# Four-layer block stack on one core: the next image turned and normalised during the third layer, sums added ahead of logits, keys fetched ahead of values, side pieces regrouped

## The chip, the cores and the metric

The kernel runs on one core of a Trainium2 chip. The metric is the device time of one execution in microseconds (us), the median of several runs. The core has a matrix engine (TensorE, PE in the profile; PEld is its weight load), a vector engine (VectorE, DVE), a scalar engine (ScalarE, ACT), GpSimd (POOL) and SyncE (SP). Each runs its own instruction list in order. They meet at semaphores: an instruction can wait for a count, and can raise one when it is done. DMAs are issued by SP, ACT and POOL.

## The reference, cut to what matters

Eight images of 56 x 56 x 256 floats go through four layers, each `x = x + layer(_gn(x))`, where `_gn` normalises groups of eight channels over a whole image.

```python
x = x + _L0_conv_ref(_gn(x), ...)   # attention: 49 regions of 64 tokens, each picks 4 regions,
                                    # of 256 scores per query the best 32 are kept; depthwise 3x3 ("lepe")
x = x + _L1_conv_ref(_gn(x), ...)   # two depthwise convs, Sobel, 5 steps of a diffusion update
x = x + _L2_conv_ref(_gn(x), ...)   # attention: 64 windows of 49 tokens, each picks 4 windows,
                                    # keys and values scaled by a gate; depthwise 3x3 per window
x = x + _L3_conv_ref(_gn(x), w)     # full 3x3 convolution, 256 to 256 channels, weights of sign only
```

The "third layer" is the second attention, `L2`. In the code, projection, output and attention come in two kinds: `l = 0` or `attend0` for the first attention, `l = 1` or `attend2` for the second. Norms are numbered 0 to 3 by their layer.

## The kernel before, in words

Each engine has one list, with a loop over the eight images in it. Per image the lists go through the same stages: turn the image (56 transposes on PE from `tok_in`, evacuated by ACT and DVE into `x_new`, with statistics by DVE), norm 0, projection 0, attention 0, output 0, norm 1, layer 1, norm 2, projection 1, attention 2, output 1 (the output of the third layer), norm 3. The fourth layer of an image runs as side work (`pe_tile`) inside attention 0 of the next one, and for the last image at the end.

A norm (`dve_gn`, L1358) is a chain over engines: DVE sums the statistics, PE spreads them over a group (`pe_gn`, L575), DVE and ACT make scale and shift, and then DVE and ACT each normalise one half of the image into `xnp` (L1396, L987). For norm 3 only the scale is kept, in `gc`.

Between two images SP waits for the end of attention 2, issues seven loads of the next image (L1982), and then PE (L2028), ACT (L2053) and DVE (L2094, L2099) turn it, all after output 1 and norm 3.

Attention 2 handles 32 pairs of windows, here numbered u = 0 to 31. The lists in its loop are:

- SP (`sp_gather2`): per u one query gather and six key gathers, four pairs ahead. POOL (`pool_gather2`) gathers six value blocks.
- PE (`lap` in `pe_attend2`): score(u+2) L870, values(u-1) L908, back(u-2) L917 (turning the result), turn(u) L894 (turning the weights).
- ACT: exp(u) L1042, two key gathers L1069, turned(u-2) L1046 (evacuates the turned weights), summed(u-3) L1061 (evacuates the values' sum), two value gathers L1077.
- DVE: logits(u) L1512 to L1516, add(u-4) L1542 (adds the turned result into `att`), weights(u) L1520 and L1523.

values(u) waits for turned(u); back(u) waits for summed(u); add(u) waits for back(u); exp(u) waits for logits(u). PE's banks 6 and 7 belong to back(u) for even and odd u.

Attention 0 handles 49 regions. DVE does eight rounds of MAX8 and MATCH_REPLACE8 for each of four tiles of a region (L1584, L1588); ACT the exponentials; PE scores, turns, values and the side pieces (`aside`): either one row of the depthwise convolution (`lepe`, L695) or one tile of the fourth layer (`pe_tile`, L966), each cut in six. In a region three of the six go ahead of the first turn and three between the turns.

## Time and the profile before

| | us |
|---|---|
| median of 3 runs | 13437.48 (13433.64 to 13444.06) |
| the profiled execution | 13428.11 |
| its span, first to last instruction | 13426.4 |
| PE busy | 11266.7 (84%) |
| DVE busy | 9711.3 (72%) |
| ACT busy | 5358.4 (40%) |
| POOL busy | 4458.6 (33%) |

No engine is busy all the time, and the busiest one changes from stage to stage. So the whole-span shares say little here. The stages have to be read one by one, each for the wait that ends last in it. One image takes about an eighth of the span.

### The profile page before, as it was taken

To read this page: it belongs to the slowest core of one execution; us is meant where nothing else is said; L and a number is where in the kernel's file an instruction comes from. 1 tells how busy PE (TensorE), PEld (TensorE's weight loads), DVE (VectorE), ACT (ScalarE), POOL (GpSimd) and SP (SyncE) were. 2 spreads that over 40 slices of the span, in tenths; PEclk is the share of its full clock that TensorE was granted. 3 is DMA by queue.
4 is the path that set the end of the run, shared out by engine and by line. 5 is a ranking of instruction groups with operands and counts; after the bars stand their busy time and mean duration, and the time that the engine had idled before them with its cause. 6 is when DMAs were issued, how large, how long until landed. Compare 5 with 4: busy or idle time off the path is not lost. (4 is left out here: it accounts for less than half of the span.)

```text
span 13426.4 us, 285997 instructions
## 1 busy us (share of the span) xinstructions
PE 11266.7 (84%) x84552; PEld 7389.4 (55%) x84552; DVE 9711.3 (72%) x27618; ACT 5358.4 (40%) x14853; POOL 4458.6 (33%) x5472
## 2 busy tenths in 40 slices
PE   6889788897888878888788887889878898788978
PEld 3655446554565545655456554565546555465546
DVE  4988469884697847977479774897649976498851
ACT  3642246423463235632356222562226522365222
POOL 1225322353223432234322433224332243322532
PEclk8989889898898988989899998989988899898998
DMA  3110421004210052100522005210051101411022
GB/s 84 54 33 1 107 84 55 26 1 126 73 55 20 1 134 71 54 14 7 134 69 63 1 21 134 62 56 1 31 135 57 50 1 43 131 54 44 1 67 69
DMA packets 1125689, 746.73 MB, mean 56 GB/s; under 512 B 584307, under 2 KB 1069891, under 8 KB 1120451
## 3 DMA queue, kind: packets, MB, share of 16 engines
q1 hardware_dynamic: 937714, 574.36, 15.4%
q10 hardware_dynamic: 137680, 80.36, 2.1%
q0 software_dynamic: 49152, 77.26, 2.0%
q8 instruction: 659, 10.80, 0.3%
q14 instruction: 484, 3.96, 0.1%
HBM read 522.58 MB, written 208.75 MB: 54 GB/s over the span
## 5 line engine op out<-in xcount | busy, mean ns | idle before, releaser
L1588 DVE MATCH_REPLACE8 scratch<-scratch 128x256 f32<-128x256 f32 x6272 | 2493.4, 408 | 0.0
L1584 DVE MAX8 scratch<-scratch 128x8 f32<-128x256 f32 x6272 | 2182.7, 410 | 341.5 <-ACT scratch L1173 338.6
L1802 POOL TENSOR_TENSOR scratch<-scratch 128x256 f32<-128x256 f32 x1568 | 1140.4, 727 | 3264.6 <-ACT scratch L1181 3264.6
L1746 DVE TENSOR_TENSOR scratch<-scratch,bank 128x2240 f32<-128x2240 f32 x448 | 1112.5, 2483 | 287.9 <-ACT scratch L1308 152.0
L966 PE MATMUL bank<-w3s,xnp 128*120 128x256 bf16 x9072 | 1129.9, 275 | 155.1 <-ACT diag_g L1145 58.9
L966 PEld LDWEIGHTS bank<-w3s,xnp 128*120 128x120 bf16 x9072 | 986.5, 136 | 295.7 <-issue 295.7
L668 PE MATMUL bank<-mat,scratch 128*128 128x128 f32 x3136 | 712.4, 312 | 443.5 <-POOL scratch L1802 429.2
L1185 ACT ACTIVATE scratch<-bank 128x256 f32<-128x256 f32 x1568 | 595.5, 380 | 1137.9 <-PE bank L668 1087.4
L546 POOL DMA_DIRECT2D xnp<-v_dram x1536 | 796.8, 519 | 721.1 <-PE bank L908 327.5
L695 PE MATMUL bank<-vpad,diag 128*128 128x448 f32 x2016 | 996.9, 631 | 22.7 <-ACT att L1193 15.9
L1308 ACT ACTIVATE scratch<-bank 128x448 f32<-128x448 f32 x336 | 182.6, 543 | 1842.3 <-PE bank L833 1842.3
L1435 DVE TENSOR_SCALAR scratch<-bank,bias 128x392 f32<-128x392 f32 (+1 forms) x360 | 223.6, 650 | 919.5 <-PE bank L635 529.5
L675 PE MATMUL bank<-scratch 128*64 128x32 f32 x12544 | 739.5, 242 | 148.7 <-ACT scratch L1185 121.1
L821 PE MATMUL bank<-scratch,mat 128*128 128x448 f32 x1120 | 555.0, 578 | 356.6 <-DVE scratch L1746 288.0
L675 PEld LDWEIGHTS bank<-scratch 128*64 128x64 f32 x12544 | 562.0, 152 | 527.9 <-issue 298.9
L1180 ACT ACTIVATE scratch<-scratch 128x256 f32<-128x256 f32 x1568 | 780.8, 498 | 0.0
L1181 ACT ACTIVATE scratch<-scratch 128x256 f32<-128x256 f32 x1568 | 779.9, 497 | 0.0
L1179 ACT ACTIVATE scratch<-scratch 128x32 f32<-128x32 f32 x1568 | 498.6, 318 | 560.8 <-issue 244.6
L668 PEld LDWEIGHTS bank<-mat,scratch 128*128 128x128 f32 x3136 | 366.2, 150 | 642.8 <-POOL scratch L1802 265.7
L635 PE MATMUL bank<-xnp,w0t 128*128 (+1 forms) x1344 | 620.5, 613 | 52.9 <-ACT xnp L987 40.7
L1739 DVE TENSOR_TENSOR scratch<-scratch,xnp 128x1120 f32<-128x1120 f32 x224 | 425.0, 1936 | 324.0 <-ACT scratch L1312 324.0
L1899 POOL TENSOR_TENSOR scratch<-scratch,att 128x448 f32<-128x448 f32 x336 | 412.7, 1228 | 737.4 <-ACT scratch L1308 716.8
(251 smaller groups left out, 24018.8 us busy)
## 6 DMA issues: line engine op xcount, KB each, us to landing
scratch<-k_dram SPq DMA_DIRECT2D x1568, 64.0 KB, 1.9
scratch<-v_dram SPq DMA_DIRECT2D x1568, 64.0 KB, 2.1
xnp<-v_dram POOLq DMA_DIRECT2D x1536, 49.0 KB, 2.6
scratch<-k_dram SPq DMA_DIRECT2D x768, 49.0 KB, 2.5
diag_g<-k_dram SPq DMA_DIRECT2D x768, 49.0 KB, 2.5
scratch<-in_x SPq DMA_DIRECT2D x63, 448.0 KB, 8.0
res_dram<-att SPq DMA_DIRECT2D x16, 1568.0 KB, 6.9
q_dram<-scratch SPq DMA_DIRECT2D x56, 448.0 KB, 2.5
```

What stands on the lines that cost most here:

```text
L546: pool.dma_start(v2g[TOK2 * (t % 2):TOK2 * (t % 2) + TOK2, s, i, t // 2], v2_dram[bass.ds(ids[i * TOPK + t], 1)].rearrange("r t c -> (r t) ...
L635: mm = pe.matmul(bank[:, m, 0:n], lhsT=weight(l, q, kind, a), rhs=region_view(xnp[:, q, 1:H + 1, 1:W + 1], l, i), start=q == 0, stop=q == 1)
L668: t = pe.transpose(bank[:, 4, c * P:(c + 1) * P], ee[:, j, c * P:(c + 1) * P], ident)
L675: m = pe.matmul(bank[64 * a:64 * a + 64, 5 + s, j * HD:(j + 1) * HD], lhsT=pt[:, j % 2, c, a * 64:a * 64 + 64], rhs=vg[:, v, c, a * P + 32 ...
L695: m = pe.matmul(bank[:, 7, 0:BLK[0]], lhsT=diag[:, t, a, :], rhs=region_view(VP0[:, a, t // 3:t // 3 + H, t % 3:t % 3 + W], 0, row), start ...
L966: m = pe.matmul(o, lhsT=x, rhs=w3s[:, t, q, :], start=n == 0, stop=n == 6 * TAPS - 1)
L1180: act.activation(er[:, j, :], rem[:, s, j, :], ACT.Exp, bias=nmax[:, s, j:j + 1])
L1181: act.activation(ee[:, j, :], sc_sb[:, s, j, :], ACT.Exp, bias=nmax[:, s, j:j + 1]).then_inc(exped.sem, 1)
L1584: dve.max(best[:, s, j, 8 * k:8 * k + 8], src[:, j]).then_inc(step, 1)
L1588: dve.match_replace(rem[:, s, j], best[:, s, j, 8 * k:8 * k + 8], src[:, j], REMOVED).then_inc(step, 1)
L1746: m = dve.tensor_tensor(prod[p], coef[p], bank[:, p, 0:A1].unsqueeze(1).to_broadcast([P, TERMS, A1]), ALU.mult)
L1802: pool.tensor_tensor(ee[:, j, :], ee[:, j, :], er[:, j, :], ALU.subtract).then_inc(kept.sem, 1)
```

## The change

The next image is no longer turned between two images but in seven pieces during attention 2. SP loads one piece (448 KB) after every four gathers, into two slots in the free end of `xnp`. PE transposes the first half of a piece after turn(4n+1) and the second after turn(4n+2), into banks 6 and 7. ACT and DVE evacuate them at the fourth pair of their lap into `x_new`, which now lies in `vpad`. Norm 0 follows at the end of attention 2: its scale is made before the last add, and POOL alone normalises both halves. The sums of norm 3 move into projection 0 of the next image.

In attention 2 DVE's order changes: for the third and fourth pair of a lap add(u-4) comes ahead of logits(u). In attention 0 SP fetches the keys of the first two regions ahead of their values, PE scores both ahead of the second lepe row, and a side piece is cut as two ahead of the turns and one after each of the four turns. The two tables of layer 1 (`dve_diag`) are made before the last norms of attention 0 and not after them.

```diff
@@ pe_attend0: region
-                    for k in range(3):
+                    for k in range(2):
                         aside(k)
                 for j in range(TILES):
                     turn(r, j)
-                    if j < 3 and aside:
-                        aside(3 + j)
+                    if aside:
+                        aside(2 + j)
...
-            for k in range(PIECES):
-                lepe(1, 0, 1, k)
             pe.wait_ge(*kq_in[1].at(img, 80))
             for j in range(TILES):
                 score(1, 1, j)
+            for k in range(PIECES):
+                lepe(1, 0, 1, k)
@@ sp_gather0
-            for r in range(VS):
-                gather(r, r % 2, r, r >= 2, False)
+            for r in range(2):
+                gather(r, r % 2, r, False, False, values=False)
+            sp.wait_ge(*v_out[0].at(img, 16 * R0))
+            for r in range(2):
+                rows(r, r)
+            for r in range(2, VS):
+                gather(r, r % 2, r, True, False)
@@ sp_gather2: after each four gathers
+        def sp_load(sp, img, g, slot):
+            sp.wait_ge(*x_in.at(img, 16 * g))
+            sp.wait_ge(*x_turned.at(img, 2 * g - 2))
+            sp.dma_start(tok_in[0:TOK, slot], x[img % B, bass.ds(8 * g, 8)]...).then_inc(x_in.sem, 16)
@@ pe_attend2
+            def turn_x(g, slot, q, u):
+                if q == 0:
+                    pe.wait_ge(*x_in.at(img + 1, 16 * g + 16))
+                pe.wait_ge(*out2_evac.at(img, u + 1))
+                pe_turn_x(pe, 6 + q, tok_in[:, slot], q)
...
                     if not (first and v < 2):
+                        if not first and v == 2:
+                            pe.wait_ge(*x_evac_a.at(img + 1, n))
+                        if not first and v == 3:
+                            pe.wait_ge(*x_evac_v.at(img + 1, n))
                         back(u - 2, s)
                     turn(u, s)
+                    if not first and v in (1, 2):
+                        turn_x(n - 1, slot, v - 1, u - 3)
...
             back(NP2 - 2, 0)
+            pe_gn(pe, img, 0)
             back(NP2 - 1, 1)
@@ act_attend2: lap
                     turned(u - 2, s)
+                    if k == 3:
+                        act_evac_x(act, img + 1, n - 1, 6)
                     summed(u - 3, (k - 3) % 2)
@@ dve_attend2
-            with dve.Fori(1, NP2 // 2 - 1) as n:
-                for s in range(2):
-                    logits(2 * n + 2 + s, s)
-                    add(2 * n + s - 2, s)
-                    weights(2 * n + 2 + s, s)
-            for u in range(NP2 - 4, NP2):
+            def lap(n):
+                for k in range(KS):
+                    if k >= 2:
+                        add(KS * n + k - KS, k % 2)
+                    logits(KS * n + k, k % 2)
+                    if k < 2:
+                        add(KS * n + k - KS, k % 2)
+                    weights(KS * n + k, k % 2)
+                    if k == 3:
+                        dve_evac_x(dve, img + 1, n - 1, 7)
+            with dve.Fori(1, NP2 // KS - 1) as n:
+                lap(n)
+            lap(NP2 // KS - 1)
+            dve_gn_sums(dve, CHUNKS)
+            for u in range(NP2 - 4, NP2 - 1):
                 add(u, u % 2)
+            dve_gn_scale(dve, img, 0)
+            add(NP2 - 1, 1)
@@ new: DVE's evacuation of one piece, POOL's normalising
+        def dve_evac_x(dve, img, g, b):
+            dve.wait_ge(*x_turned.at(img, 2 * g + 2))
+            dve.tensor_copy(x_new[:, 1, bass.ds(g * CHUNK, CHUNK)], bank[:, b, 0:CHUNK]).then_inc(x_evac_v.sem, 1)
+            dve.wait_ge(*x_evac_a.at(img, g + 1))
+            dve.drain()
             for q in range(2):
+                dve.bn_stats(stats[:, q, bass.ds(g, 1), :]..., x_new[:, q, bass.ds(g * CHUNK, CHUNK)])
+        def pool_norm(pool, img, k):
+            pool.wait_ge(*gn_coef.at(img, k))
+            for q in range(2):
+                m = pool.tensor_scalar(xnp[:, q, 1:H + 1, 1:W + 1], x_new[:, q, :]..., gm[:, 3:4], gm[:, 4:5], ALU.mult, ALU.add)
+            m.then_inc(xn_p.sem, 1)
@@ pe_project, act_project, dve_project of layer 0: norm 3 of the image before
+            if l == 0:
+                pe_gn(pe, img, 3)            # after routing(); ACT: act_gn after queries(0)
+                dve_gn_sums(dve, R2)         # ahead of evacuate(0); dve_gn_scale after idx_found
@@ dve_attend0, end
             norm(REG0 - 2, 1)
+            dve.wait_ge(*side_mm.at(img, JOBS))
+            dve.wait_ge(*y_out[1].at(img, 32 * SLOTS[1]))
+            dve_diag(dve, 1, g_w)
+            dve_diag(dve, 2, g1_w, diag_g1)
             invert(REG0 - 1, 0)
             norm(REG0 - 1, 0)
@@ the loop over the images
-                sp_spill(sp, img)            # at its start; now at its end, for img + 1
...
-                pe_gn(pe, img, 0)            # and the turning of the image ahead of it, on PE, ACT, DVE
+                pe.wait_ge(*xn_p.at(img, 0))
...
-                pe_gn(pe, img, 3)            # at its end; now once behind the loop, for the last image
```

The first image is loaded and turned ahead of the loop as before, and then normalised by POOL. In the last image the first one is loaded and turned once more, and not used.

## Rows read from the trace of the kernel before

**Rows 1.** Windows: us, busy by engine (count), PE clock, DMA share, GB/s.

```profile
1730.00:1758.00 28.00, 9.87 (x61) 9.53 (x62) 18.09 (x48) 7.22 (x10) 8.84 (x2) 0.64 0.28 117
1864.00:2481.00 617.00, 523.59 (x4884) 375.59 (x4884) 582.72 (x2498) 386.89 (x1283) 168.79 (x221) 0.90 0.20 58
3193.00:3341.00 148.00, 105.99 (x657) 58.89 (x640) 66.38 (x232) 42.47 (x136) 87.10 (x168) 0.78 0.71 172
```

**Rows 2.** Timeline of DVE, first to second image: start, us, line, idle before.

```profile
1728.89 0.57 DVE L1636 BATCH_NORM_STATS2 stats<-res  x1 [0.22 <-issue]
...
1738.34 0.62 DVE L2094 COPY att<-bank 128x448 f32<-128x448 f32 x1 [4.93 <-PE bank L2028]
...
1740.12 0.60 DVE L2094 COPY att<-bank 128x448 f32<-128x448 f32 x1
...
1757.74 6.75 DVE L1412 TENSOR_REDUCE scratch<-xnp 128x392 f32<-128x3136 f32 x2 [1.16 <-ACT xnp L987]
...
1770.18 0.68 DVE L1435 TENSOR_SCALAR scratch<-bank,bias 128x448 f32<-128x448 f32 x1 [2.06 <-PE bank L635]
```

**Rows 3.** Timeline of PE in the same stretch.

```profile
1703.10 23.03 PE L773 MATMUL bank<-att,p2s 128*128 x64 [1.14 <-DVE att L1542]
...
1736.54 8.59 PE L2028 MATMUL bank<-mat,scratch 112*128 112x112 f32 x56 [5.26 <-issue]
...
1757.74 12.30 PE L635 MATMUL bank<-xnp,w0t 128*128 128x448 f32 x24 [5.08 <-ACT xnp L987]
...
1774.58 2.70 PE L635 MATMUL bank<-xnp,w0t 128*128 x4 [1.52 <-DVEq L1450]
```

**Rows 4.** Timeline of POOL in the same stretch.

```profile
1768.32 1.15 POOL L1795 COPY vpad<-scratch 128x448 f32 x2 [25.89 <-DVE scratch L1435]
```

**Rows 5.** The page's costliest groups, two of DVE in layer 1.

```profile
L1746 DVE TENSOR_TENSOR scratch<-scratch,bank 128x2240 f32<-128x2240 f32 x448 | 1112.5, 2483 | 287.9 <-ACT scratch L1308 152.0
...
L1739 DVE TENSOR_TENSOR scratch<-scratch,xnp 128x1120 f32<-128x1120 f32 x224 | 425.0, 1936 | 324.0 <-ACT scratch L1312 324.0
```

**Rows 6.** Timeline of ACT in attention 2 of the second image.

```profile
3252.76 0.46 ACT L1042 ACTIVATE scratch<-scratch 128x196 f32<-128x196 f32 x1 [1.68 <-PE bank L908]
...
3257.14 0.46 ACT L1042 ACTIVATE scratch<-scratch 128x196 f32<-128x196 f32 x1 [1.64 <-PE bank L908]
...
3259.20 0.38 ACT L1046 ACTIVATE scratch<-bank 98x256 f32<-98x256 f32 x1 [1.51 <-issue]
```

**Rows 7.** Instructions of L1042 (exp) in 3230 to 3301.

```profile
L1042 ACT ACTIVATE scratch<-scratch x16: 457/459/460, 3230.4 to 3297.2; 128x196 f32<-128x196 f32 x16
```

**Rows 8.** Timeline of DVE around the rows 6.

```profile
3254.28 0.36 DVE L1512 TENSOR_TENSOR scratch<-bank,scratch 128x196 f32<-128x196 f32 x1 [0.27 <-issue]
...
3255.15 0.15 DVE L1516 TENSOR_SCALAR scratch<-scratch 128x1 f32<-128x1 f32 x1
3257.45 0.55 DVE L1542 SCALAR_TENSOR_TENSOR att<-bank,small,att 128x98 f32 x2 [2.14 <-PE bank L917]
...
3262.64 0.54 DVE L1542 SCALAR_TENSOR_TENSOR att<-bank,small,att 128x98 f32 x2 [2.21 <-PE bank L917]
```

**Rows 9.** Timeline of PE around the rows 6.

```profile
3259.88 1.97 PE L908 MATMUL bank<-xnp,scratch 98*64 98x256 f32 x8 [0.66 <-ACT scratch L1061]
3261.78 0.69 PE L917 MATMUL bank<-mat,scratch 128*128 128x128 f32 x2
3262.27 0.63 PE L894 MATMUL bank<-mat,scratch 128*98 128x128 f32 x2
```

**Rows 10.** Timeline of PE in attention 0, tenth region.

```profile
2010.67 6.69 PE L695 MATMUL bank<-vpad,diag 128*128 128x448 f32 x12
```

**Rows 11.** Timeline of DVE: twelfth region of attention 0, then output 0.

```profile
2021.70 1.41 DVE L1584 MAX8 scratch<-scratch 128x8 f32<-128x256 f32 x4 [4.07 <-ACT scratch L1173]
...
2491.19 0.63 DVE L1634 TENSOR_TENSOR res<-res,scratch 128x448 f32 x1 [0.69 <-ACT scratch L1260]
```

**Rows 12.** Timeline of SP at the end of attention 2.

```profile
1703.16 5.88 SPq L1982 DMA_DIRECT2D scratch<-in_x  x7
```

More of the change, by code:

```diff
@@ L121, in dram, with stage @@
             return nc.dram_tensor(name, shape, dt, kind="Internal").ap()
[L123 to L124 removed]
+        def stage(name, per, credit=0, base=0):
+            stages.append(Stage(ctx.enter_context(nc.semaphore(name)), per, credit, base))
             return stages[-1]
@@ L332, in build_blocks @@
         zeroed = stage("zeroed", 0)
-        x_in = [stage(f"x_in{g}", 16) for g in range(CHUNKS)]
+        x_in = stage("x_in", 16 * CHUNKS)
         x_turned = stage("x_turned", 2 * CHUNKS)
@@ L493, in sp_gather0, with gather @@
         def sp_gather0(sp, img):
-            def gather(r, s, v, wait, wait_v):
+            def gather(r, s, v, wait, wait_v, values=True):
                 ids = numbers(SP, r * TOPK, TOPK, REG0)
@@ L503, in gather, with rows @@
                     sp.wait_ge(*pv_done.at(img, r - VS + 1))
+                    sp.sem_inc(passed, 1)
+                for t in range(TOPK if values else 0):
+                    sp.dma_start(vg[64 * (t % 2):64 * (t % 2) + 64, v, t // 2], v_dram[bass.ds(ids[t], 1)].rearrange("r t c -> (r t) c")).then_inc(v_in[v].sem, 16)
+            def rows(r, v):
+                ids = numbers(SP, r * TOPK, TOPK, REG0)
                 for t in range(TOPK):
@@ L533, in sp_gather2 @@
                 gather(s, s, False)
-            with sp.Fori(1, NP2 // KS) as n:
-                for s in range(KS):
-                    gather(KS * n + s, s, True)
+            sp_load(sp, img + 1, 0, 0)
+            for s in range(KS):
+                gather(KS + s, s, True)
+            sp_load(sp, img + 1, 1, 1)
+            with sp.Fori(1, NP2 // KS // 2 - 1) as n:
+                for i in range(XS):
+                    for s in range(KS):
+                        gather(2 * KS * n + KS * i + s, s, True)
+                    sp_load(sp, img + 1, 2 * n + i, i)
+            for s in range(KS):
+                gather(NP2 - 2 * KS + s, s, True)
+            sp_load(sp, img + 1, CHUNKS - 1, 0)
+            for s in range(KS):
+                gather(NP2 - KS + s, s, True)
         def pool_gather2(pool, img):
@@ L611, in routing, with turn @@
                 pe.sem_inc(passed, 1)
-            def turn(i, u):
+            def turn(i, u, early=True):
                 if u == 0:
                     pe.wait_ge(*qkv_evac_v[l].at(img, 3 * i + 2))
+                if l == 0 and u == 1 and early:
+                    pe.wait_ge(*gn_var.at(img, NORMS[3]))
+                    pe.sem_inc(passed, 1)
                 pe.wait_ge(*vtk_evac[l].at(img, 4 * i + u - 1))
@@ L947, in pe_attend2 @@
             lap(0, first=True)
-            with pe.Fori(1, NP2 // VS - 1) as n:
-                lap(n)
+            with pe.Fori(0, NP2 // VS // 2 - 1) as n:
+                for i in range(XS):
+                    lap(2 * n + 1 + i, slot=i)
             lap(NP2 // VS - 1, last=True)
@@ L1781, in dve_layer1 @@
             dve.drain().then_inc(res_done.sem, 1)
+        def pool_norm(pool, img, k):
+            pool.wait_ge(*gn_coef.at(img, k))
+            pool.sem_inc(passed, 1)
+            for q in range(2):
+                m = pool.tensor_scalar(xnp[:, q, 1:H + 1, 1:W + 1], x_new[:, q, :].rearrange("p (y x) -> p y x", x=W), gm[:, 3:4], gm[:, 4:5], ALU.mult, ALU.add)
+            m.then_inc(xn_p.sem, 1)
         def pool_project(pool, img, l):
```

235 lines of the change are left out of this document (132 added, 103 removed).

## The prediction

> **What bounds the kernel now.** I read the stages of one image first, because no engine is busy throughout, and then, in each stage that the change touches, the timelines of the engines side by side. Three stages matter. Times are those of the first and second image; the other images repeat them.
>
> Between two images little runs: of 28 us PE is busy for 9.87 and its clock is at 0.64 of full [rows 1]. Output 1 ends on DVE at 1729.46 (1728.89 + 0.57) [rows 2]. Then come norm 3, the turning (PE from 1736.54) and norm 0, until projection 0 starts at 1757.74 and its second row at 1774.58 [rows 3]. This is a plain gap, there seven times.
>
> Attention 0 is bound by DVE: 582.72 of 617 us busy [rows 1]. What DVE still waits there is some 4 us in each of five laps of eight regions, as before the twelfth region [rows 11].
>
> Attention 2 has no full engine: of 148 us PE is busy for 105.99, DVE for 66.38, ACT for 42.47 [rows 1]. It moves at one pair per 4.45 us ((3297.2 - 3230.4) / 15) [rows 7]. ACT's list, with its DMA issues between the activations, takes 4.38 us for a pair (3252.76 to 3257.14) [rows 6] and is the tightest ring in the middle of the stage. POOL's and SP's gathers run nearly as tight, and SP's decide the last few pairs. DVE has slack by the busy count, so everything hangs on whether its new waits lie inside that slack or on the ring.
>
> **Part 1, the gap.** After the change PE goes from output 1 (ending 1703.10 + 23.03 = 1726.1) straight into projection 0 and has its 12.30 us done by 1738.4, if `xnp` is ready [rows 3]. DVE starts the pooling sums at 1729.46, not at 1757.74 [rows 2]. From there to the second projection row the chain took 16.84 us (1774.58 - 1757.74) [rows 3]. It loses the wait of 2.06 for PE [rows 2] and gains about 1.4 for the sums of norm 3 (an estimate). So the second row starts at 1745.6, and the gain is 29.0 us. The scale of norm 3 (PE, ACT and DVE together some 3 us) falls behind the routing, where DVE next waits for PE for longer than that: nothing. Cover gone, it would be 3 us each time.
>
> POOL's normalising shows no row of its kind. Its nearest row is the copy of 128 x 448, 0.575 us each (1.15 / 2) [rows 4]. At that rate 3136 elements take 4.0 us and both halves 8.1; at half that rate 16. It can start with the scale, about when output 1 starts, and PE asks for its result 23 us later: hidden at both ends, and it costs nothing of itself. But DVE's adds of output 1 read two SBUF tensors while POOL runs. Such an instruction of DVE in layer 1, beside POOL work, took 1936 ns for 1120 elements, 1.73 ns an element, where one that reads a PSUM bank instead took 2483 ns for 2240, 1.11 ns [rows 5]. So the first adds are slowed. The first would start some 3 us after PE (an estimate: two groups of matmuls and one evacuation) and meets the second half of POOL's work; I charge 1.5 us, between 0 and 5. Net 27.5 us, seven times: **-193 us** (-168 to -203).
>
> The Trainium skill, page "SBUF — State Buffer", section "SBUF: two separate sides", has a sharper rule that speaks against this step: the pair of ports which VectorE and GpSimd share is locked for a whole instruction, so that a VectorE instruction with two SBUF inputs waits until the GpSimd one ends. By that rule the first add waits for the whole second half, about 4.1 us instead of 1.5, or 18 us more in all; the trace's slower elements point the same way.
>
> At the start, image 0 is normalised by POOL alone, on the path: +5 us (0 to 13).
>
> **Part 2, attention 0.** The lepe piece ahead of the first turn is 12 matmuls in 6.69 us, 0.56 each [rows 10]. ACT waits for that turn, the copies of the scores for region r+2 are queued behind it on ACT, and DVE waits for them. The regrouping takes one tap, two matmuls, from ahead of the first turn: 1.1 us. The piece that now follows the last turn falls into PE's wait for ACT. Two lepe regions in a row delay the same copy, so 2.2 of the 4.07 us [rows 11] should go. Five laps: -11 us (0 to -19). In the tile regions DVE does not wait: nothing. Of the start: DVE's first region waits for the first keys alone, and the index chain sets these. Score 1 goes ahead of 18 matmuls and is early, but nobody waits for it. The second lepe row now waits for the second keys, and ACT's first pieces for the fourth layer are queued behind it: +1.5 us (0 to 3, an estimate from one gather's issue). The value gathers that are moved behind the second keys are used much later: nothing.
>
> The two tables of layer 1 now run while DVE waits for the last region. Output 0's first add then starts as soon as ACT's first evacuation is there, which was waited for 0.69 us after the tables' end [rows 11] but only because DVE was late: I take -1.3 us (0 to -2). Together -10.8 us an image, eight times: **-86 us** (-160 to +16).
>
> **Part 3, attention 2, DVE's order.** This is the step that decides. In the rows, ACT's exp at 3257.14 is exp(14); the adds at 3257.45 and 3262.64 are add(10) and add(11). add(u-4) can't start before back(u-4), which PE runs behind values(u-3), which waits for turned(u-3), which stands on ACT behind exp(u-1). The rows show this chain: exp(14) at 3257.14, turned(12) at 3259.20 [rows 6], values(12) at 3259.88 for 1.97, back(11) at 3261.78 [rows 9], add(11) at 3262.64 [rows 8]: 5.50 us. One pair earlier, with PE faster, exp(13) at 3252.76 [rows 6] to add(10) at 3257.45 [rows 8] is 4.69. Today this harms nobody, as logits(u) goes first. With add(u-4) ahead, exp(u) comes after the add (0.55), the logits (3254.28 to 3255.30, 1.02) [rows 8] and two handovers (0.2, an estimate). So exp(u-1) to exp(u) is 5.1 + 1.77 = 6.8 us where it was 4.45: +2.4 for the third and fourth pair of a lap. It is a ring of true waits; no slack of DVE can shorten it. Six laps of two such pairs: 12 x 2.4 = 28.8 us. In the last lap ACT has no key gathers and its chain is shorter: +1.4.
>
> **Part 4, attention 2, the piece turned.** DVE's evacuation stands ahead of logits(4n+4). It waits for PE's second transposes, behind turn(4n+2), which PE reaches only after values(4n+1), which waits for turned(4n+1), behind exp(4n+3) on ACT. By the same rows: exp to the turn two pairs back is 5.13 us (3257.14 to 3262.27) [rows 6, 9], some 4.7 with PE faster half of the time; the turn 0.5; four transposes 0.61 (8.59 / 56 x 4) and their handover, together 1.2 (eight took 1.80 until DVE's first copy, 1736.54 to 1738.34) [rows 2, 3]; copy and statistics 1.78 (copy to copy) [rows 2]; logits and handover 1.12. That is 9.3 us from exp(4n+3) to exp(4n+4) against 4.45: +4.9, between six pairs of laps: 29.4 us. ACT's own copy of a piece (0.55) and PE's transposes lie beside that. SP's load costs 0.84 us of issue (5.88 / 7) [rows 12], six times ahead of gathers; once the ring is 6.7 us or more per pair on average, SP waits for PE and this is covered. If the ring stayed at 4.45 it would cost its 5 us.
>
> At the end the sums (1.4), the last piece's evacuation and the scale ahead of the last add, which all of output 1 waits for, cost +4.2 us. Per image 28.8 + 1.4 + 29.4 + 4.2 = 63.8 us, eight times: **+510 us**. With the faster steps (exp to add 4.4) it is 46 an image, +370; with all steps as the slow ones, 76, +610. PE has less to do per us then, and its clock, 0.78 here and 0.64 in the gap [rows 1], is the likelier to be low: so I don't take less than the middle.
>
> **Sum.** -193 + 5 - 86 + 510 = +236 us. Against the profiled execution's 13428.1 (span 13426.4 and 1.7 around it) that is 13664. The median of the runs is 9.4 us higher, which gives 13673 us. Own range, with the ends not all met at once: 13530 to 13820.
>
> **The rivals.**
> - *DVE's slack hides both waits* and the change does what it seems made for. DVE is busy for only 45% of attention 2 [rows 1]. Then attention 2 pays SP's loads (5 us, since SP decides its last pairs) and the end (4.2), 74 us in all: -193 + 5 - 86 + 74 = -200, 13238 us. Against it stands the ring, which is made of waits in the program and not of busy time. This is the case on the other side. It decides if exp(u) can start less than 4.45 us after exp(u-1) with the add between them, and the rows give 6.4 at best.
> - *Only the order costs*: if DVE reaches its evacuation so late that the transposes are done, part 4 is about 1 us of work a lap. Per image 28.8 + 1.4 + 6 + 4.2 = 40.4, in all 323: +49, 13487 us.
> - *The port rule above holds in full, and POOL is at half the copy's rate*: the first adds stand for up to 8 us more at each output: +60, 13733 us.
> - *The gap isn't closed*, as projection 0 still waits for POOL: 13 to 29 us stay, up to +193: 13866 us. POOL would have to need 23 us for what its copies do in 8.
>
> **How the numbers follow.** Forecast 0.66; slack hides all 0.14; order alone 0.10; port rule 0.06; gap stays 0.04. The range 13470 to 13820 holds the forecast's own range, the order alone and the port rule, and leaves out the first rival and the last. A measurement of this kernel can't tell 0.2% (27 us) from no change. Faster: 0.15, the first rival and little of the second. Same: 0.04. Slower: 0.81.
>
> **What would show it.** Right: exp (L1042's successor) steps of about 4.4, 6.8, 6.8 and 9.3 us in a lap; attention 2 some 60 us longer from its first score to output 1; DVE idle ahead of its add and ahead of its copy of a piece, both released by PE; PE's clock there below 0.78. Projection 0 within 2 us of output 1's last matmul, and the gap's 28 us gone; five waits of DVE in attention 0 at about 2 us. Wrong, if the steps of exp stay equal at about 4.5 us, or if PE waits for `xnp` after output 1. The forecast falls with the first.

## The result, and the profile after

| | before | after |
|---|---|---|
| median | 13439.33 (13433.64 to 13444.06) | 13597.52 (13592.77 to 13607.34) |
| profiled execution | 13428.11 | 13607.34 |
| its span | 13426.4 | 13604.6 |

The changed kernel is slower by 158 us, a ratio of 1.0119 with an interval of 1.0101 to 1.0136. The spans differ by 178 us. The profiled execution of before lies 11 us below the median of its kind and that of after 10 us above, which makes the 20 us between the two differences. Stages below are compared by the two traces, so they have to add up to 178.

Window of the changed kernel over the 32 pairs of attention 2 in the second image, with the columns of [rows 1]:

```profile
3227.00:3411.00 184.00, 117.78 (x640) 68.37 (x640) 67.67 (x229) 38.77 (x128) 87.08 (x168) 0.69 0.63 151
```

DVE is busy for 67.67 us of 184 in the pairs, and PE's clock there is 0.69, where [rows 1] had 0.78. The two traces name the ends of this stage by the exps, 32 of the second image in the kernel before:

```profile
L1042 ACT ACTIVATE scratch<-scratch x32: 457/458/460, 3200.2 to 3331.1; 128x196 f32<-128x196 f32 x32
```

and in the changed kernel, with what ACT waited for ahead of all its exps of eight images (us, times):

```profile
L1114 ACT ACTIVATE scratch<-scratch x32: 457/458/461, 3226.9 to 3410.5; 128x196 f32<-128x196 f32 x32
...
  DVE scratch L1615: 763.2, 201
```

So the pairs take 183.6 us (3410.5 - 3226.9) where they took 130.9. L1615 is the end of the logits. The same view of the kernel before has 165.0 us in 87 waits for it. The logits became the last to arrive. The other images agree: over all eight the pairs take 183.4 us in the mean where they took 130.9.

A lap of ACT in the timeline of the changed kernel, four steps:

```profile
3293.77 0.46 ACT L1114 ACTIVATE scratch<-scratch 128x196 f32<-128x196 f32 x1 [4.95 <-DVE scratch L1615]
...
3298.20 0.46 ACT L1114 ACTIVATE scratch<-scratch 128x196 f32<-128x196 f32 x1 [1.69 <-issue]
...
3304.21 0.46 ACT L1114 ACTIVATE scratch<-scratch 128x196 f32<-128x196 f32 x1 [3.24 <-DVE scratch L1615]
...
3310.65 0.46 ACT L1114 ACTIVATE scratch<-scratch 128x196 f32<-128x196 f32 x1 [3.76 <-DVE scratch L1615]
...
3319.49 0.46 ACT L1114 ACTIVATE scratch<-scratch 128x196 f32<-128x196 f32 x1 [5.70 <-DVE scratch L1615]
```

The steps are 4.43, 6.01, 6.44 and 8.84 us, the last one into the next lap. Over all images and the laps with a piece, the means are 4.4, 6.3, 6.7 and 9.05 us, where the kernel before has 4.4, 4.4, 4.3 and 4.8. DVE in the same stretch stands ahead of its adds (L1641) and its copy of a piece (L1487), and PE is the releaser each time, as the prediction asked:

```profile
3302.70 0.55 DVE L1641 SCALAR_TENSOR_TENSOR att<-bank,small,att 128x98 f32 x2 [2.30 <-PE bank L963]
...
3309.14 0.55 DVE L1641 SCALAR_TENSOR_TENSOR att<-bank,small,att 128x98 f32 x2 [3.69 <-PE bank L963]
...
3316.42 0.62 DVE L1487 COPY vpad<-bank 128x448 f32 x1 [4.52 <-PE bank L617]
```

Between the images, the rows of POOL, PE and DVE that answer to [rows 2, 3]:

```profile
1764.58 5.90 POOL L1904 TENSOR_SCALAR xnp<-vpad,gm 128x3136 f32<-128x3136 f32 x2 [15.80 <-DVEq L1466]
...
1765.70 4.94 PE L819 MATMUL bank<-att,p2s 128*128 x7 [3.40 <-DVE att L1641]
...
1792.33 11.87 PE L679 MATMUL bank<-xnp,w0t 128*128 128x448 f32 x24 [2.45 <-issue]
...
1811.57 3.35 PE L679 MATMUL bank<-xnp,w0t 128*128 x4
```

```profile
1769.58 1.31 DVE L1749 TENSOR_TENSOR res<-res,scratch 128x392 f32 x1 [4.61 <-ACT scratch L1332]
...
1791.77 0.57 DVE L1751 BATCH_NORM_STATS2 stats<-res  x1 [0.22 <-issue]
1796.26 6.75 DVE L1507 TENSOR_REDUCE scratch<-xnp 128x392 f32<-128x3136 f32 x2 [3.92 <-issue]
```

PE goes from output 1 into projection 0 with no wait for `xnp`, which POOL had at 1770.48. The two idle times ahead of the projection that nothing releases, 2.45 us on PE and 3.92 on DVE, come at all seven boundaries (2.24 to 2.94 and 3.66 to 4.24 us). From the end of output 1 to the second projection row it is 19.2 us (1811.57 - 1792.34), where it was 45.1 (1774.58 - 1729.46) [rows 2, 3].

In attention 0, DVE's waits and the end of the stage (compare [rows 11]):

```profile
1931.83 1.41 DVE L1695 MAX8 scratch<-scratch 128x8 f32<-128x256 f32 x4 [6.38 <-ACT scratch L1244]
...
2054.00 1.41 DVE L1695 MAX8 scratch<-scratch 128x8 f32<-128x256 f32 x4 [0.80 <-ACT scratch L1244]
...
2497.31 5.12 DVE L1498 TENSOR_SCALAR diag<-mat,g_w 128x128 f32<-128x128 f32 x18
2502.55 4.49 DVE L1498 TENSOR_SCALAR diag_g<-mat,g_w 128x128 f32<-128x128 f32 x18
...
2507.37 0.29 DVE L1716 TENSOR_TENSOR scratch<-bank,scratch 128x128 f32<-128x128 f32 x1
2514.14 0.63 DVE L1749 TENSOR_TENSOR res<-res,scratch 128x448 f32 x1 [6.48 <-ACT scratch L1332]
```

The wait of 4.07 us, with twelve regions done, is 0.80 us now. The whole of MAX8 is shorter, but the last two rows come later than forecast.

### The profile page after: what moved, and what is told of

Its sections match the earlier page's. It is cut to its first block and busy times, and to the rows that moved or that the text cites. A ratio compares the mean times of both kernels' runs of the same rounds, so it can differ in the third digit from the quotient of the medians.

```text
span 13604.6 us, 286610 instructions
## 1 busy us (share of the span) xinstructions
PE 11274.2 (83%) x84612; PEld 7398.0 (54%) x84612; DVE 9703.9 (71%) x27657; ACT 5335.7 (39%) x14854; POOL 4470.4 (33%) x5522
## 5 line engine op out<-in xcount | busy, mean ns | idle before, releaser
L1029 PE MATMUL bank<-w3s,xnp 128*120 128x256 bf16 x9072 | 1165.1, 275 | 205.2 <-ACT diag_g L1219 85.4
L741 PE MATMUL bank<-vpad,diag 128*128 128x448 f32 x2016 | 965.7, 606 | 31.0 <-ACT att L1264 24.8
L954 PE MATMUL bank<-xnp,scratch 98*64 98x256 f32 x2048 | 404.3, 530 | 554.3 <-ACT scratch L1133 419.7
L721 PE MATMUL bank<-scratch 128*64 128x32 f32 x12544 | 683.7, 240 | 76.2 <-ACT scratch L1256 75.2
```

The costliest lines, as they stand in the source:

```text
L721: m = pe.matmul(bank[64 * a:64 * a + 64, 5 + s, j * HD:(j + 1) * HD], lhsT=pt[:, j % 2, c, a * 64:a * 64 + 64], rhs=vg[:, v, c, a * P + 32 ...
L741: m = pe.matmul(bank[:, 7, 0:BLK[0]], lhsT=diag[:, t, a, :], rhs=region_view(VP0[:, a, t // 3:t // 3 + H, t % 3:t % 3 + W], 0, row), start ...
L1029: m = pe.matmul(o, lhsT=x, rhs=w3s[:, t, q, :], start=n == 0, stop=n == 6 * TAPS - 1)
```

## The experiments

### One wait at a time in attention 2

The first run gives back one of DVE's two new orders, the second the other, the third both, and the fourth puts the first of them alone into the kernel before.

```diff
@@ e1_logits_first
-                    if k >= 2:
-                        add(KS * n + k - KS, k % 2)
                     logits(KS * n + k, k % 2)
-                    if k < 2:
-                        add(KS * n + k - KS, k % 2)
+                    add(KS * n + k - KS, k % 2)
                     weights(KS * n + k, k % 2)
```

> The changed kernel with one edit: in attention 2 DVE does logits(u) ahead of add(u-4) for all four pairs of a lap again; the turning of the next image stays. Theory 1 (the order closes a ring exp, turned, values, back, add, logits, exp): the steps of exp to the third and fourth pair fall from 6.3 and 6.6 us to about 4.4, the step to the first pair of a lap stays at 9.1. Six laps of 4.1 us and about 1 in the last: 26 us an image, 8 x 26 = 208 us less than the changed kernel, 13390 us. Theory 2 (attention 2 is longer because of the added work on PE, DVE and ACT and PE's lower clock, and the order costs nothing): all steps stay as they are, 13598 us.

Measured: 13343.81 us, 0.9935 of before (0.9918 to 0.9951), 254 us less than the changed kernel, where 208 were expected. The third and fourth steps are back at 4.4 and 4.3 us. The step to the first pair did not stay either: it fell from 9.05 to 8.4 us in the mean, which is about half of the difference; the rest is in the last lap.

```diff
@@ e2_copy_later
                     logits(KS * n + k, k % 2)
+                    if k == 0 and evac:
+                        dve_evac_x(dve, img + 1, n - 2, 7)
...
                     weights(KS * n + k, k % 2)
-                    if k == 3:
-                        dve_evac_x(dve, img + 1, n - 1, 7)
```

> The changed kernel with one edit: DVE's copy and statistics of a piece are moved from behind weights(4n+3) to behind logits(4n+4), one place later; the same work is done. Theory 1 (the wait for PE's second transposes stands ahead of logits(4n+4), so the exps wait for it): the step to the first pair of a lap falls from 9.1 us to about 5.3 (4.4, and 1.8 us of copy and statistics ahead of weights, of which the exp's 1.0 us lies beside it), six times 3.8 = 23 us an image, 183 us in all: 13415 us; the third and fourth steps stay at 6.3 and 6.6. Theory 2 (what costs is the work itself, and PE, which holds score and values back behind its transposes): the step stays near 9, 13598 us.

Measured: 13465.21 us, 1.0019 (1.001 to 1.0029), 132 us less than the changed kernel, where 183 were expected. The step to the first pair fell further than expected, from 9.05 to 4.9 us in the mean, but part of the wait moved with the copy: the next step rose from 4.4 to 5.6 us.

> The changed kernel with both edits, logits first for all pairs and the copy of a piece behind logits(4n+4). Theory 1, if the two waits are separate rings: the gains add, 208 + 183 = 391 us less, 13207 us, and steps of about 4.4 us with one of 5.3 in a lap. If the rings share their time (the copy's wait grows when the pairs get shorter), the step to the first pair stays above 6 and the time is 13300 or more. Theory 2 (work and clock): 13598 us.

Measured: 13202.1 us, 0.9829 (0.9812 to 0.9845), 395 us less than the changed kernel. The two single gains add up to 386 us, so the waits are two separate rings. That the total comes so near to the 391 expected is in part luck, as one term was 46 us too low and the other 51 too high.

```diff
@@ e4_before_adds_first (to the kernel before)
-                for s in range(2):
-                    logits(2 * n + 2 + s, s)
-                    add(2 * n + s - 2, s)
-                    weights(2 * n + 2 + s, s)
+                for k in range(KS):
+                    if k >= 2:
+                        add(KS * n + k - KS, k % 2)
+                    logits(KS * n + k, k % 2)
+                    if k < 2:
+                        add(KS * n + k - KS, k % 2)
+                    weights(KS * n + k, k % 2)
```

> The kernel before with one edit: add(u-4) ahead of logits(u) for the third and fourth pair of a lap, and nothing of the turning. Theory 1: two steps of exp in each of six laps are about 6.5 us instead of 4.4, +25 us an image and 1.4 in the last lap, 8 x 26 = +210 us: 13650 us. Theory 2 (DVE has slack, busy for 45% of the stage): 13440 us.

Measured: 13649.47 us, 1.016 (1.0143 to 1.0177), 214 us more than before.

The exps of the second image, and ACT's idle time until the logits over all eight images (us, times), in e1:

```profile
L1114 ACT ACTIVATE scratch<-scratch x32: 457/459/461, 3188.7 to 3339.3; 128x196 f32<-128x196 f32 x32
...
  DVE scratch L1615: 373.5, 128
```

in e2:

```profile
L1114 ACT ACTIVATE scratch<-scratch x32: 457/458/461, 3208.0 to 3376.6; 128x196 f32<-128x196 f32 x32
...
  DVE scratch L1615: 615.2, 188
```

in e3:

```profile
L1114 ACT ACTIVATE scratch<-scratch x32: 457/458/462, 3171.7 to 3303.9; 128x196 f32<-128x196 f32 x32
...
  DVE scratch L1615: 247.2, 129
```

and in e4:

```profile
L1042 ACT ACTIVATE scratch<-scratch x32: 457/458/460, 3232.1 to 3390.4; 128x196 f32<-128x196 f32 x32
...
  DVE scratch L1516: 481.7, 158
```

The pairs take 150.6 us in e1, 168.6 in e2, 132.2 in e3 and 158.3 in e4, against 183.6 and 130.9. Each order is a ring of its own: the one costs 27.4 us in the kernel before (158.3 - 130.9) and 33.0 in the changed one (183.6 - 150.6), the other 15.0 (183.6 - 168.6) to 18.4 (150.6 - 132.2). In the mean of the eight images the first costs 25.3 and 33.0 us, the second 16.9 and 16.5. All of the turning's work is still in e3, beside DVE with 68.5 of 134 us busy, and costs 1.3 us there, 3.0 in the mean of the eight images. So the busy-time rival falls. PE's lower clock is no cause of its own either: with the waits gone it is back by itself. While it was low it made PE's part of the rings longer (eight matmuls of values take 1.98 us in some steps and 1.08 in others), and how much of the rings' price that is, no run separates.

```profile
3171.00:3305.00 134.00, 99.17 (x640) 59.55 (x640) 68.52 (x233) 39.42 (x129) 84.87 (x163) 0.80 0.89 205
```

That is the window of e3 over the pairs of the second image: clock 0.80, where the changed kernel has 0.69.

### What is left in a lap

In e3 two steps of a lap are still longer (5.3 and 4.7 us in the mean) than the other two (4.4 and 4.3). Not all of that is new: in the kernel before the first of them already took 4.8 us and the second 4.4, so some 0.8 us a lap is left. Two runs looked for the cause.

```diff
@@ e10_stats_later (to e3)
                     if k == 0 and evac:
-                        dve_evac_x(dve, img + 1, n - 2, 7)
+                        dve_copy_x(dve, img + 1, n - 2, 7)
                     add(KS * n + k - KS, k % 2)
                     weights(KS * n + k, k % 2)
+                    if k == 0 and evac:
+                        dve_stats_x(dve, img + 1, n - 2)
```

> The version with logits first and the copy behind logits(4n+4), and with one edit more: the two statistics of a piece go behind weights(4n+4) instead of behind the copy. Theory 1 (what is left of a lap's longer steps, 5.3 and 4.7 us where the others are 4.4, is the statistics' 1.15 us ahead of weights): the second step falls to 4.4 and the first by up to 0.5, 3 to 5 us an image, about 13170 us. Theory 2 (what is left comes from PE's eight transposes of a piece, which stand ahead of score and values): the steps stay, 13202 us.

Measured: 13213.2 us, 0.9831 (0.9814 to 0.9847), and 132.3 us for the exps of the second image (3179.2 to 3311.5). Nothing is gained: DVE's statistics are not on the ring.

```diff
@@ e12_quarter_loads (to e3)
-            sp.dma_start(tok_in[0:TOK, slot], x[img % B, bass.ds(8 * g, 8)]...)
+            sp.dma_start(tok_in[0:TOK, slot, 0:1], x[img % B, bass.ds(8 * g, 2)]...)
```

> The version with logits first and the copy behind logits(4n+4), 13202 us, but SP loads only a quarter of each piece (two of its eight rows, 112 KB instead of 448 KB; the rest of the slot keeps old data, so from the second image on the images computed are others; the instructions are the same in number and order). Theory 1 (what is left of a lap's longer steps, 5.3 and 4.8 us, is the key gathers landing late behind 448 KB on the same DMA engines: PE's score waits for them 0.9 to 1.2 us there, 4.8 us in the second image): these waits fall below 1.5 us an image and the 32 exps span 128 to 130 us instead of 132.2; 8 x 3 = 24 us less, 13178 us. Theory 2 (it is SP's issue of the load, ahead of the next gathers, and PE's eight transposes, which both stay): the waits and the span stay, 13202 us.

This kernel leaves out three quarters of every image from the second on, so its output is not that of the reference; only its times are of use.

Measured: 13199.2 us, 0.9826 (0.981 to 0.9842), and 133.2 us for the exps (3177.6 to 3310.8). The size of the load is not it either. In all images together PE's score waits 40.2 us for keys with the small loads (23.6 + 16.6) and 39.3 with the full ones (30.8 + 8.5). What both have is PE's eight transposes of a piece and SP's list, here e12's timeline of SP across a load:

```profile
3226.75 2.95 SPq L545 DMA_DIRECT2D diag_g<-k_dram  x6
3230.35 0.34 SPq L589 DMA_DIRECT2D xnp<-in_x  x1
3232.20 0.38 SPq L542 DMA_DIRECT2D scratch<-q_dram  x1
...
3236.76 0.38 SPq L542 DMA_DIRECT2D scratch<-q_dram  x1
```

From gather to gather it is 4.56 us without a load (3232.20 to 3236.76) and 6.02 with one between (3226.18 to 3232.20, the former from the row ahead of these). Over all laps of e12 the medians are 4.54 and 5.66 us, and in e3, with the full loads, the same. So one DMA of 0.34 us costs about 1.1 us, on a list that has none to spare: in e3 SP waits for others for only 0.2 us in the 134. That fits what is left of a lap, but no run took the load off SP, and none took the eight transposes off PE. So SP's list is a likely cause and not a shown one.

### Attention 0 and output 0

```diff
@@ e7_before_pieces (to the kernel before)
-                    for k in range(3):
+                    for k in range(2):
                         aside(k)
...
-                    if j < 3 and aside:
-                        aside(3 + j)
+                    if aside:
+                        aside(2 + j)
```

> The kernel before with one edit: a side piece's six parts go two ahead of the first turn and one behind each of the four turns of a region. Theory 1 (this makes the whole gain of attention 0): DVE's waits ahead of every eighth region, 3.8 to 4.9 us, fall to 1.0 to 1.4, and the four-row stretch of MAX8 is 594 us long instead of 607: -13 us an image, 13334 us. Theory 2 (the prediction's size, only 2.2 us of each wait go): -11 us an image, 13350 us. Theory 3 (the gain of the changed kernel comes from the start of the attention, keys first and the score ahead of the second row): less than 5 us an image, 13400 us or more.

Measured: 13327.68 us, 0.9922 (0.9906 to 0.9939), 110 us less than before. First and last MAX8 of the second image, in e7:

```profile
L1584 DVE MAX8 scratch<-scratch x784: 387/411/453, 1857.5 to 2446.9; 128x8 f32<-128x256 f32 x196
```

and in the kernel before:

```profile
L1584 DVE MAX8 scratch<-scratch x784: 383/408/432, 1864.2 to 2470.8; 128x8 f32<-128x256 f32 x196
```

589.4 us against 606.6 (the other images of e7 lie between 591 and 592): 15 to 17 us. The single waits of DVE of 3.8 to 4.5 us fall to 1.4 or less, and one of 1.5 us goes as a whole. The changed kernel has 593.2 (1901.4 to 2494.6, the same view), so something in it gives 2 to 4 us back.

```diff
@@ e9_start_undone (to the changed kernel)
-            for r in range(2):
-                gather(r, r % 2, r, False, False, values=False)
...
+            for r in range(VS):
+                gather(r, r % 2, r, r >= 2, False)
@@ PE: lepe(1, 0, 1, k) ahead of score(1, 1, j) again; ACT: its evacuation ahead of the copies
```

> The changed kernel with the start of attention 0 as it was: keys and values of each region fetched together, all of it behind the values' write, and the second row of the depthwise convolution ahead of score 1. Theory 1 (the new start delays the third region, since ACT's first pieces of the fourth layer and the copy stand behind the second row): the stretch of MAX8 falls from 593.9 us to 591.5, as it was where the kernel before got the regrouped pieces alone, and the wait ahead of the first MAX8 rises by 0.6 us (17.2 against 16.6): -1.8 us an image, 13593 us. Theory 2 (the start costs nothing, and the 2.4 us come from elsewhere): 593.9 and 13607 us.

Measured: 13561.43 us in one run. DVE's wait ahead of its third region:

```profile
1915.80 1.41 DVE L1691 MAX8 scratch<-scratch 128x8 f32<-128x256 f32 x4 [4.91 <-ACT scratch L1240]
```

The changed kernel has 6.38 ahead of the third region and 1.41 ahead of the fourth, e9 4.91 and none: 2.9 us an image, against some 0.6 that the new start saves ahead of the first MAX8 (15.8 against 16.40). Of the 46 us between the two profiled runs this is about 20 (by the whole stretch of MAX8, 26). Most of the rest lies in attention 2, 15.5 us over the eight images, where single images differ by some us, and it isn't explained.

```diff
@@ e5_tables_back (to the changed kernel)
-            dve_diag(dve, 1, g_w)
-            dve_diag(dve, 2, g1_w, diag_g1)
             invert(REG0 - 1, 0)
             norm(REG0 - 1, 0)
+            dve_diag(dve, 1, g_w)
+            dve_diag(dve, 2, g1_w, diag_g1)
```

> The changed kernel with the two tables of layer 1 made behind the last norm of attention 0 again. Theory 1 (the move cost time: the tables take 9.6 us beside POOL's work where they took 7.2, so the last norm is late by 1.0 us, and PE, idle before it, starts output 0 at a lower clock): from the last MAX8 group to the end of output 0 it is about 2 us shorter, 39.8 us as in the kernel before where the changed kernel has 41.9, 17 us in all: 13581 us. Theory 2 (the prediction: the move gains 1.3 us an image, and the 2 us more come from something else): the stage is 43 us, 13608 us.

Measured: 13613.19 us in one run, and 41.5 us from the last MAX8 group to the end of output 0. Both theories fall: the norm is early again and the tables take 3.6 us each, yet only 0.4 us come back. The rows of e5 show why, in output 0:

```profile
2499.52 3.60 DVE L1498 TENSOR_SCALAR diag<-mat,g_w 128x128 f32<-128x128 f32 x18
...
2514.33 0.63 DVE L1749 TENSOR_TENSOR res<-res,scratch 128x448 f32 x1 [0.22 <-issue]
...
2517.40 0.63 DVE L1749 TENSOR_TENSOR res<-res,scratch 128x448 f32 x1 [0.22 <-issue]
```

A turn of DVE's loop over seven rows takes 3.07 us (2517.40 - 2514.33) with an idle 0.22 at its start, and it is the same in the changed kernel. In the kernel before the same turn has no such idle time (2494.05 to 2496.88, 2.83 us):

```profile
2494.05 0.62 DVE L1634 TENSOR_TENSOR res<-res,scratch 128x448 f32 x1
...
2496.88 0.63 DVE L1634 TENSOR_TENSOR res<-res,scratch 128x448 f32 x1
```

Seven turns make 1.7 us, and in e5 it is ACT that waits for DVE there. The instructions of the loop are the same, and nothing releases the idle time. That it comes from where the loop lies in DVE's list is a guess. In the changed kernel itself ACT and PE pace output 0 at 1.50 us an evacuation. By its rows the end comes 2 us late in two parts: the last norm is 1.0 us late, and ACT's second evacuation comes 2.76 us behind its first where it was 1.75, while PE's clock is lower (0.53 in its first 7 us, 0.73 before). No run shows what the stage would take with the tables behind the norm and the loop at 2.83 us a turn.

### Between two images

```diff
@@ e6_norm_twice (to the changed kernel)
+            for q in (0, 1):
+                pool.tensor_scalar(xnp[:, q, 1:H + 1, 1:W + 1], x_new[:, q, :]..., gm[:, 3:4], gm[:, 4:5], ALU.mult, ALU.add)
+            pool.drain()
             for q in range(2):
                 m = pool.tensor_scalar(xnp[:, q, 1:H + 1, 1:W + 1], x_new[:, q, :]..., gm[:, 3:4], gm[:, 4:5], ALU.mult, ALU.add)
```

> The changed kernel, but POOL normalises both halves twice, one pass behind the other, with the same result. POOL is then busy from 1764.6 to about 1776.5 in the second boundary where it ended at 1770.5. Theory 1 (DVE's add with two SBUF inputs stands until POOL's instruction ends): the first add takes 1.3 us as before, and one or two more take 2 us and above; output 1 is 2 to 4 us longer. Theory 2 (both only get slower while they run side by side): four or five adds take 0.8 to 1.0 us instead of 0.57, and output 1 is as long as it was or up to 1 us longer. In both the projection starts within 0.5 us of output 1's end, since PE asks for xnp only at about 1789.9; were POOL's work on the path, PE would wait 5.9 us more seven times. The first image pays 5.9 us in any case. 13604 us by theory 2, 13625 by theory 1.

Measured: 13668.87 us in one run. POOL and DVE in the second boundary:

```profile
1770.04 5.90 POOL L1904 TENSOR_SCALAR xnp<-vpad,gm 128x3136 f32<-128x3136 f32 x2 [11.68 <-DVEq L1466]
1782.51 6.21 POOL L1907 TENSOR_SCALAR xnp<-vpad,gm 128x3136 f32<-128x3136 f32 x2 [6.57 <-issue]
```

```profile
1782.92 2.96 DVE L1749 TENSOR_TENSOR res<-res,scratch 128x392 f32 x1
1786.10 0.57 DVE L1751 BATCH_NORM_STATS2 stats<-res  x1 [0.22 <-issue]
1786.73 2.40 DVE L1749 TENSOR_TENSOR res<-res,scratch 128x392 f32 x1
```

The second pass began 6.57 us later than I had reckoned, in the middle of output 1, and so met DVE's adds all the better. Two adds of 0.57 us stand for 2.96 and 2.40 and end as POOL's two instructions end (1785.88 and 1789.13, against some 1785.5 and 1788.7). The statistics between them, with one SBUF input, take their 0.57. Output 1 is 4 us longer. All eight images show it: each has two adds of 2.4 to 3.1 us, and every one of them ends 0.4 us behind an instruction of POOL. It goes the other way too: POOL's second instruction of that pass, which begins while such an add is still under way, took 3.26 us in the second image and as much in the others, where it takes 2.95 alone. This is a stop for a whole instruction, not a sharing. The Trainium skill's rule, page "SBUF — State Buffer", section "SBUF: two separate sides", says just this, and the trace agrees. In the changed kernel the same stop costs 0.74 us (1.31 - 0.57), as POOL is all but done when the first add comes. The total, 13669 us, is 61 above the changed kernel's profiled run, more than either theory had. The gaps between the images and the start of the first image account for some 30 of it. Another 33 lie between output 0 and attention 2, 4.1 us an image, which the edit doesn't touch, and they stay open.

```diff
@@ e8_loops_moved (to the changed kernel)
-            with dve.Fori(0, B) as img:
-                dve_project(dve, img, 0)
...
-                dve_output(dve, img, 1)
+            dve_image(0)
+            with dve.Fori(1, B) as img:
+                dve_output(dve, img - 1, 1)
+                dve_image(img)
+            dve_output(dve, B - 1, 1)
@@ the same for PE
```

> The changed kernel with the loops over the images of PE and DVE turned: the first image up to attention 2 stands ahead of the loop, and each turn of the loop begins with output 1 of the image before. So the jump back of both engines lies where both wait for one another (DVE waits 4.61 us, PE 3.40 us there), and not ahead of projection 0. Theory 1 (the 3.92 us in which DVE, and the 2.45 us in which PE waits for nothing in the records, are the jump back to the start of the loop): both are below 0.5 us ahead of projection 0, the second projection row comes 2.5 to 3.5 us earlier after output 1, and 7 x 3 = 21 us go: 13580 us. Theory 2 (the waits belong to the work there, a semaphore or the pooling's first access): they stay, 13600 us.

Measured: 13598.71 us in one run. Ahead of projection 0 DVE's idle time is 0.32 us and PE has none. The second projection row, and DVE's first pooling:

```profile
1796.70 3.35 PE L679 MATMUL bank<-xnp,w0t 128*128 x4
```

```profile
1781.38 6.75 DVE L1507 TENSOR_REDUCE scratch<-xnp 128x392 f32<-128x3136 f32 x2 [0.32 <-issue]
```

From the end of output 1 to the second row it is 15.6 us (1796.70 - 1781.07, the last statistics' end), where the changed kernel needs 19.2. At the other six boundaries DVE's idle time is 0.30 to 0.32 us as well. So the 3.92 and the 2.45 us belong to the jump back of a long loop. But the total is the same within what single runs differ by: some 3.6 us are gained behind output 1 in the mean, and some 2 us more stand between the last exp and output 1, where the jump lies now. Whether these are a part of it that the wait doesn't cover stays open.

### The edits together

e10 with the edits of e5 and e9 (none of the three is shown to gain by itself), and for the first image:

```diff
-            pe.wait_ge(*x_in.at(0, 16 * CHUNKS))
             for g in range(CHUNKS):
+                if g < NF:
+                    pe.wait_ge(x_first[g], 16 if g < NF - 1 else 16 * (CHUNKS - NF + 1))
```

> The version before with four edits more than the changed kernel's order: logits first, the copy behind logits(4n+4) with its statistics behind weights, the start of attention 0 and the place of the tables as they were, and PE turning the first image's pieces as their loads land (the first three by themselves, the other four together). From the single runs: -1.8 and -0.4 us an image for the start and the tables, 17 us in all, and some 7 us at the start of the first image, where PE now waits for all seven loads until 108.05 instead of 97.06. 24 us below the version with the statistics later: about 13150 us; if nothing of it adds, 13175 us.

Measured: 13184.17 us, 0.9808 (0.9792 to 0.9824). It is 255 us faster than the kernel before and 413 faster than the changed one. The first projection starts at 128.3 us instead of 132.6, 4.3 us earlier, where 7 were expected: the last four pieces, which have one wait together, hold PE's transposes until 109.02. The interval overlaps that of e3, so against e3 only a gain of some 20 us is likely, not shown. Its stretch of MAX8 is 590.3 us in the mean where e3 has 593.6, which is what e9 gave in attention 0.

## Why the forecast was right, and where not

Forecast 13673 us, measured 13597.5: slower, for the reason given, by less. By the spans, 178 us against 236.

**Part 1, the gap.** Forecast -27.5 us seven times. Output 1's end to the second row gained 25.9 (45.1 - 19.2), and output 1 is 0.3 us longer (26.6 against 26.4): -25.6. The step that failed is the length of the chain behind output 1. I took the 16.84 us of before and set no price on the jump back of the loop, 3.92 us on DVE and 2.45 on PE. Before, it had lain under the waits for the turning. So projection 0 came 2.45 us behind output 1 and not within the 2 that were named as a sign. The estimate for POOL was 8.1 us and it took 5.90, so the contention cost 0.74 where I had 1.5. The port rule in full, which would have charged 4.1, was right as a mechanism (e6) and wrong only in that POOL was still working.

**The start.** Forecast +5, measured +13.1 (119.46 to 132.59). POOL's norm took 2.9 us more than DVE's and ACT's (5.90 against 3.01). The other 10 us I had not seen in the diff: PE now waits for all seven loads ahead of the first transpose, at 108.05 us where it had begun at 97.06. The rows of the kernel before, of the changed one and of e11, in this order:

```profile
97.06 1.77 PE L2028 MATMUL bank<-mat,scratch 112*128 112x112 f32 x8 [38.17 <-DMA scratch<-in_x]
```

```profile
108.05 8.50 PE L617 MATMUL bank<-mat,scratch 112*128 112x112 f32 x56 [48.67 <-DMA scratch<-in_x]
```

```profile
109.02 5.77 PE L615 MATMUL bank<-mat,scratch 112*128 112x112 f32 x32 [5.38 <-DMA scratch<-in_x]
```

**Part 2, attention 0.** Forecast -10.8 us, measured about -11, but no term of it is right, so the agreement is luck. The side pieces give 15.5 (e7) and not 11, as 2.4 us or more of each wait go and not 2.2, and in e7 a wait of 1.5 us that I hadn't counted goes too. The start costs 2.4 to 3 (e9) and not 1.5. The stage behind the last MAX8 is 2.1 us longer and not 1.3 shorter; e5 gave back 0.4 of it, so how much of it the tables make is not shown. The ends that I gave for the eight images, -160 and +16, do not follow from my terms either: these add up to -168 and +24. With the tables I had taken DVE's late start as what output 0 waits for. In [rows 11] and the rows after it ACT and PE pace that stage, and DVE makes up for a late start by itself; ahead of the last norm the tables stand on the path, 2.4 us slower beside POOL (5.12 + 4.49 against 7.23).

**Part 3, the order.** Forecast 6.8 us for the third and fourth step, measured 6.01 and 6.44 in the lap shown, 6.3 and 6.7 in the mean, or 25.6 us an image where I had 28.8. I had called 6.4 the least that the rows allow. The ring is the one described: from the third exp of the lap to the next add it took 4.93 us (3304.21 to 3309.14), one pair earlier 4.50 (3298.20 to 3302.70), and from add to exp 1.51. I had 5.1 and 1.77. Alone it costs 214 us in the kernel before (e4), where 28.8 + 1.4, eight times, is 242.

**Part 4, the piece turned.** Forecast 9.3, measured 8.84, with 4.22 us from exp to the turn instead of 4.7. In the mean it is 9.05, so the new step is nearly right, and the larger error is in what I took it from: I used 4.45 for every step before, and this one took 4.8 there. So it costs 25.7 us an image and not 29.4. The end of the stage cost 1.6 us in the mean and not 4.2. Parts 3 and 4 together: 54 us an image against 63.8, in all 432 against 510. This is the term that carries the miss. I said that the clock would make the steps no faster than the middle of the two cases; the clock fell as said (0.69), and the steps were still nearer to the fast ones.

**The rivals.** "DVE's slack hides both" is what e3 is: 13202 us, where I had put that case at 13238. It did not come about in the changed kernel for the reason given, true waits that no slack can shorten. "The order only" falls by e2, where the copy's wait alone is worth 132 us. The port rule with POOL at half the copy's rate: the stop is there (e6), but POOL was faster than its copy. "The gap isn't closed" falls by PE's row at 1792.33.

The sum by the traces: -25.6 x 7 + 13 - 11 x 8 + 54 x 8 = 178 us.

## What to carry to other kernels

Work that fits into an engine's idle time can still stop it, if it stands in the list ahead of what others wait for: draw the chain from the event that the new wait needs back to the instruction queued behind it, and if that closes a ring, its length is the new pace, whatever the busy share. Here the cure was to keep the work and move each wait one place, behind the logits: 395 us for two edits. And when a gap is closed, ask what was hidden in it, as the jump back of a loop and one wait for all loads had been.

## What was not expected of the hardware

- The jump back of a loop over a whole image left DVE idle for 3.92 us and PE for 2.45, with no releaser; with the jump under another wait (e8), both were gone from there.
- POOL stood for 6.57 us between two instructions of its list (e6), and for 6.54 behind the normalising in the changed kernel at each of the seven boundaries, again with no releaser; in the first image, ahead of the loop, it was 0.17. Its cause wasn't tried.
- A small loop of DVE took 3.07 us a turn in one kernel and 2.83 in another, with the same instructions.
- DVE's tables took 5.12 and 4.49 us beside POOL's and ACT's work and 3.6 alone, POOL's own product 0.80 instead of 0.72.
- POOL's `tensor_scalar` of 3136 elements took 2.95 us, 0.94 ns an element, faster than its copy of [rows 4] (1.28).
